# One core, conditioned ternary feed-forward layer: weights in the layout of their products, ternary weights made in place, block 0's second product over four banks

## The chip, the cores and the metric

One core of one Trainium2 chip. The time is that of the device for one execution, in microseconds. Kernels are compared by the median over their runs; the kernel before was run three times.

## The reference, cut to what matters

```
w = weights[conditions]                      # 128 batches, each picks one [64, 64] of 200
x2 = einsum('bct,bcd->bdt', x, w)            # x is [128, 64, 512]
ternarize(W): d = 0.05*max|W|; mask = |W| > d
              alpha = sum(|W| where mask) / count(mask);  Wq = alpha*sign(W)*mask
h = gelu(einsum('bsd,hd->bsh', x2, ternarize(W1)) + b1)     # W1 is [2048, 512], erf gelu
y = einsum('bsd,hd->bsh', h, ternarize(W2)) + b2            # W2 is [512, 2048]
s = max|y|/7 + 1e-8;  out = x + clip(round(y/s), -7, 7)*s   # one s for the whole tensor
```

All tensors are float32. Three maxima over whole tensors (W1, W2, y) and two counts must be known before what follows them can be computed.

## The kernel before, in words

The 8192 rows of x are 16 blocks of 512. A block goes through the **condition** product c (8 batches, two halves), the **first** product (hidden value h, 16 slices of 128, each 4 parts of T1T times 2 halves of c, so 128 matmuls of 512 columns), gelu, and the **second** product (4 row tiles of 16 slices times 2 halves, again 128 matmuls). Every float32 operand on the left is cut into a high and a low float16 half: ScalarE makes the high half as scale times value (`high_x`, `high_c`, `high_h`), VectorE the low half (`low_x`, `low_c`, `low_h`, line 742). The scales are powers of two, made from a maximum across partitions, which needs VectorE's reduction and then GpSimd's `partition_all_reduce` (`all_max`, lines 375 to 378). The ternary weights are exact in one float16.

The engines run their own lists of instructions, written by hand, and wait for each other by counted semaphores; there is no planner. PSUM is eight banks: `psH`, four for h; `psC`, two for c, the first of them also `psN` for the counts; `psY`, two for the second product and, before, for turned weights. `g` holds four slices of gelu, and also c in float32 (`cf`), so c of the next block can only be copied once all of a block's low halves are made.

The start: W1 comes as it lies in memory, with h on the partitions; eight pieces on SyncE's queue, then x of block 0. ScalarE makes |W1|, VectorE its maximum (803). On GpSimd (340 to 372) the rows to gather are computed, eight indirect loads put the condition matrices on the diagonals of `wdirect`, and identity matrices are made; W2's load waits for these gathers. After the all-reduce of W1's maximum (first use of line 378) VectorE makes `mask1` (819) and `pos1` (822). TensorE counts the mask against ones (464, `count1`) and turns the weights: `turn1` (478), 128 columns at a time, as two times positive minus mask, `turn2` (484) for W2 against an identity (all of it line 474). ScalarE copies each turned slice to its place (`store1` 615, `store2` 620). TensorE's list is at 488 to 530: turns stand `AHEAD` slices ahead of the first product of block 0, and `TURNS2` puts W2's turns in between. VectorE's list for the hidden part of block 0 is at 834 to 868: maxima of W2 (836), low halves, and four `ternary2` (759, 760). W2's alpha comes from line 873 on VectorE and the counting `Abs` with a sum on ScalarE (664). In the second product tile follows tile, over two banks, with one of them stored (747) while the other is filled. Block 1's condition is direct too (float32 x against `wdirect`, 427), its first half ahead of block 0's second product and its second half in it. From block 2 on the condition is in halves (432), and a hardware loop takes blocks 1 to 14. At the end y is rounded by the one scale, x is added, and the output is stored while x is loaded again.

## Time and profile before

| | us |
|---|---|
| median of 3 runs | 1044.91 |
| lowest, highest | 1043.93, 1045.49 |
| the profiled execution, its own time | 1044.68 |
| its span, first to last instruction | 1042.9 |
| TensorE busy in it | 939.4 |
| VectorE busy | 648.7 |
| ScalarE busy | 554.0 |
| GpSimd busy | 157.8 |

The profiled execution takes 1.8 us around its span. Busy times are sums over the span; matmul ends are modelled, so the distance between starts of stretches of matmuls is the better measure. In the rows PE is TensorE, DVE VectorE, ACT ScalarE, POOL GpSimd, SP SyncE; a q behind a name is the engine's sequencer.

### The profile page before, as it was taken

The numbers are of one execution on the slowest core, as the hardware profiler recorded it, in microseconds if no ns is written. First come the engines' busy times: TensorE is split into PE (matmuls) and PEld (weight loads), VectorE is DVE, ScalarE is ACT, GpSimd is POOL, SyncE is SP. The second block draws the span as 40 slices with busy tenths as digits, with TensorE's granted clock in tenths as the row PEclk, the third lists the DMA queues.
The fourth block names the chain that finished last, engine by engine and source line by source line (L and its number), as shares of the span: only waits on it lengthen the run. The fifth ranks groups of instructions, "written<-read, shape, count | busy, mean of one in ns | idle before, by whom it ended". The sixth has DMA issues, their size and how long they took to land.

```text
span 1042.9 us, 15013 instructions
## 1 busy us (share of the span) xinstructions
PE 939.4 (90%) x5265; PEld 449.9 (43%) x5265; DVE 648.7 (62%) x1007; ACT 554.0 (53%) x710; POOL 157.8 (15%) x213
## 2 busy tenths in 40 slices
PE   0599999999999999999999999999999999999600
PEld 0355444444444444444444444444444444444200
DVE  3499766666665657666666666566666656633492
ACT  3489282736546473827274564738282745535290
POOL 4022303030110303030302102030303021000000
PEclk9799999999999999999999999999999999999855
DMA  6510030211111211203012212111030111105899
GB/s 219 201 44 4 19 73 11 62 29 41 44 47 40 50 40 38 52 10 71 20 40 45 45 40 50 40 46 44 10 80 10 41 46 44 40 0 181 306 384 377
DMA packets 40592, 77.89 MB, mean 75 GB/s; under 512 B 3952, under 2 KB 4352, under 8 KB 40064
## 3 DMA queue, kind: packets, MB, share of 16 engines
q1 hardware_dynamic: 36304, 73.47, 24.0%
q0 software_dynamic: 4096, 3.94, 1.3%
q10 hardware_dynamic: 176, 0.27, 0.1%
q8 instruction: 9, 0.15, 0.1%
q14 instruction: 7, 0.06, 0.0%
HBM read 60.89 MB, written 16.78 MB: 74 GB/s over the span
## 4 chain that ended last, share of the span: by engine, by line
PE 77%; issue 11%; DVE 4%; ACT 3%; POOL 2%; DMA 1%; DVEq 0%; SPq 0%; POOLq 0%; ACTq 0%
PE ps L444 38%; PE ps L456 35%; PE ps L432 3%; ACT y L692 1%; PE ps L474 1%; DVE wts L960 1%; ACT y L664 1%; POOL ws L356 1%; DMA yx<-in_x 1%; DVE st L709 1%; DVE y L822 0%; DVE y L960 0%; DVE wts L819 0%; DMA condb<-in_itok_B 0%; DVE st L768 0%
## 5 line engine op out<-in xcount | busy, mean ns | idle before, releaser
L444 PE MATMUL ps<-yc,wts 128*128 128x512 f16 x2048 | 447.4, 379 | 0.6 <-ACT g L596 0.6
L456 PE MATMUL ps<-wts 128*128 128x512 f16 x1920 | 419.3, 379 | 0.7 <-ACT wts L620 0.7
L444 PEld LDWEIGHTS ps<-yc,wts 128*128 128x128 f16 x2048 | 199.6, 98 | 238.9 <-ACT g L596 1.1
L456 PEld LDWEIGHTS ps<-wts 128*128 128x128 f16 x1920 | 185.9, 98 | 220.3 <-ACT wts L620 0.9
L742 DVE SCALAR_TENSOR_TENSOR wts<-g,st,wts 128x512 f16<-128x512 f32 x256 | 186.3, 748 | 144.0 <-ACT wts L601 142.1
L596 ACT ACTIVATE g<-ps,b1t,st 128x512 f32<-128x512 f32 x256 | 197.9, 773 | 117.5 <-PE ps L444 107.4
L601 ACT ACTIVATE wts<-g,st 128x512 f16<-128x512 f32 x256 | 181.0, 713 | 0.0
L583 ACT ACTIVATE xs<-yx,st 128x2048 f16<-128x2048 f32 x28 | 56.1, 2002 | 144.3 <-DVE st L777 144.3
L378 POOL PARTITION_ALL_REDUCE st<-st x46 | 21.5, 468 | 670.3 <-DVE st L711 414.2
L356 POOL DMA_INDIRECT wg<-in_L_cond_weights,ids x112 | 106.5, 951 | 41.3 <-issue 28.6
L747 DVE SCALAR_TENSOR_TENSOR y<-ps,st,b2b 128x512 f32 (+1 forms) x56 | 41.9, 748 | 78.1 <-PE ps L456 78.0
L792 DVE SCALAR_TENSOR_TENSOR xs<-yx,st,xs 64x2048 f16<-64x2048 f32 x28 | 65.8, 2352 | 31.5 <-ACT ws L584 31.1
L768 DVE TENSOR_REDUCE st<-yx 128x1 f32<-128x2048 f32 x28 | 64.0, 2286 | 23.6 <-DMA yx<-in_x 14.3
L576 ACT ACTIVATE g<-ps,st 128x1024 f32<-128x1024 f32 x28 | 31.2, 1114 | 78.4 <-PE ps L432 65.0
L590 ACT ACTIVATE yc<-g,st 128x1024 f16<-128x1024 f32 x32 | 35.0, 1140 | 60.4 <-DVE st L719 60.4
L692 ACT ACTIVATE y<-y,st 128x2048 f32<-128x2048 f32 (+2 forms) x17 | 27.5, 1706 | 27.0 <-DVE st L944 27.0
L754 DVE TENSOR_REDUCE ymax<-y (+1 forms) x56 | 38.2, 683 | 5.2
L735 DVE SCALAR_TENSOR_TENSOR yc<-g,st,yc 128x1024 f16<-128x1024 f32 x32 | 40.7, 1311 | 0.3 <-ACT yc L590 0.3
L709 DVE TENSOR_REDUCE st<-g 128x4 f32<-128x2048 f32 x16 | 36.6, 2286 | 5.8 <-ACT g L576 5.8
L432 PEld LDWEIGHTS ps<-ws,xs 128*128 128x128 f16 x896 | 30.0, 98 | 6.6
L432 PE MATMUL ps<-ws,xs 128*128 128x64 f16 x896 | 30.7, 193 | 0.0
L536 PE MATMUL ps<-wts 128*128 128x512 f16 x128 | 27.8, 379 | 0.0
(118 smaller groups left out, 380.9 us busy)
## 6 DMA issues: line engine op xcount, KB each, us to landing
yx<-in_x SPq DMA_DIRECT2D x56, 512.0 KB, 6.0
out<-wts SPq DMA_DIRECT2D x12, 512.0 KB, 10.2
y<-in_x SPq DMA_DIRECT2D x5, 1024.0 KB, 9.6
wts<-in_x SPq DMA_DIRECT2D x10, 512.0 KB, 6.9
y<-in_L_ffn_W SPq DMA_DIRECT2D x8, 512.0 KB, 8.7
wts<-in_x SPq DMA_DIRECT2D x4, 1024.0 KB, 6.3
y<-in_L_ffn_W SPq DMA_DIRECT2D x4, 1024.0 KB, 8.0
out<-y SPq DMA_DIRECT2D x4, 1024.0 KB, 12.5
```

Source lines behind the costliest of these rows:

```text
L356: nc.gpsimd.indirect_dma_start(out=wdirect[side, j // 2, side] if direct else wg[:, j, :], out_offset=None, in_=w_rows[:, :], in_offset=ba ...
L432: last = nc.tensor.matmul(psC[:, k, j * C:(j + 1) * C], xs[:, n, tk], ws[:, a, n, :], start=(a == 0), stop=(a == 1))
L444: last = nc.tensor.matmul(psH[:, j % HB, :], T1T[:, k, j * P:(j + 1) * P], csp[:, a, k, :], start=(k == 0 and a == 0), stop=(k == KT - 1 a ...
L456: last = nc.tensor.matmul(psY[:, r % 2, :], hsp[:, a, j, r * P:(r + 1) * P], T2T[:, j, :], start=(j == 0 and a == 0), stop=(j == HT - 1 an ...
L583: nc.scalar.activation(xs[:, js, :], xd, ACT.Copy, scale=sxw[:, 0:1])
L596: nc.scalar.activation(g[:, j % HB, :], psH[:, j % HB, :], ACT.Gelu, bias=b1t[:, j:j + 1], scale=ascale).then_inc(g_made, 1)
L601: nc.scalar.activation(hsp[:, 0, j, :], g[:, j % HB, :], ACT.Copy, scale=s_h).then_inc(hhi_made, 1)
L709: lk(nc.vector.tensor_reduce(pm, cf, AX.X, ALU.max, apply_absolute_value=True))
L742: nc.vector.scalar_tensor_tensor(out=hsp[:, 1, j, :], in0=g[:, j % HB, :], scalar=s_h, in1=hsp[:, 0, j, :], op0=ALU.mult, op1=ALU.subtract ...
L747: nc.vector.scalar_tensor_tensor(out=tile_y, in0=psY[:, r % 2, :] if bank is None else bank, scalar=yscale, in1=b2b[:, :], op0=ALU.mult, o ...
L768: nc.vector.tensor_reduce(xw[:, 0:1], xd, AX.XY, ALU.max, apply_absolute_value=True)
L792: nc.vector.scalar_tensor_tensor(out=low, in0=flat(xd[C:P, :, :]), scalar=sxw[C:P, 0:1], in1=low, op0=ALU.mult, op1=ALU.subtract)
```

## The change

W1, W2 and b1 are handed over turned, each in one piece per partition in the order of its product; this rearrangement is in `kernel`, ahead of the launch. So the turns, their identities and their stores are gone. `ternary1` and `ternary2` write the float16 weights straight to `T1T` and `T2T` from W and a mask; for W1 the mask is 0.5 where |W1| is over the threshold and the weights are plus or minus 0.5, and the scale of h has a factor 2 for it; for W2 they are made as before. Counts are matmuls of mask or `neg2` against twos (`count1`, `count2`, 16 each). W2's sum of values comes from eight relu passes on ScalarE (`relu2`), and its sum of ternary values as an accumulated output of `ternary2`.

Order: x of block 0 is loaded ahead of W1, W2 follows W1 with no wait, x of block 1 behind it (in `xs`), b2 later on ScalarE's queue. The indices are computed on VectorE. Block 0 and block 1 gather with four indirect loads each into `wg`, and ScalarE spreads them (`spread_w`). The scale of block 0's c comes from the maxima of x and the gathered weights, not of c; its halves are made straight from PSUM (`high_c0`, `low_c0`). Both halves of block 1's condition stand between block 0's two products. Block 0's second product has h outermost and the four row tiles inside, over four banks (`psY0`): two of `psY`, two of `psH`. The loop over blocks 1 to 14 and the end are the same but for shifted counts and the place of each slice in `T1T`.

The core of the diff (four spaces or more of the margin are left out; unchanged lines have a blank ahead):

```
-    AHEAD = 6
...
+T1T = wts[:, 0:KT * H].rearrange("p (c k h) -> p c k h", c=WCH, k=KT)
...
-psC0 = psH[:, 0:2, :].rearrange("p i (k r) -> p (i k) r", k=KT // 2)
+psC0 = psY[:, :, :].rearrange("p i (k r) -> p (i k) r", k=KT // 2)
+psC1 = psH[:, 0:2, :].rearrange("p i (k r) -> p (i k) r", k=KT // 2)
 psN = ps[:, HB, :]
+psY0 = [psY[:, 0, :], psY[:, 1, :], psH[:, 2, :], psH[:, 3, :]]
...
+    def load_weight(to, source, pieces, loaded):
+        size = KT * H // pieces
+        for c in range(pieces):
+            part = slice(c * size, (c + 1) * size)
+            sp.dma_start(to[:, part], source[:, part]).then_inc(loaded[c], 16)
     load_direct(0)
-    sp.wait_ge(w_gathered[1], 16 * HALF)
-    for n in range(RT):
-        sp.dma_start(w2s[:, n, :], W2_v[:, n, :]).then_inc(w2_loaded[n], 16)
+    load_weight(w1s, W1.rearrange("p c k h -> p (c k h)"), LOADS, w1_loaded)
+    load_weight(w2s, W2.rearrange("p j n -> p (j n)"), WCH, w2_loaded)
+    load_direct(1)
     load_half(0, DIRECT * BB)
-    sp.wait_ge(t1_made, WCH)
-    sp.wait_ge(w1abs_made, LOADS)
-    load_direct(1)
...
+    def gather_direct(b):
+        for r in range(RT):
+            nc.gpsimd.indirect_dma_start(
+                out=wg[:, b * RT + r, :], out_offset=None, in_=w_rows[:, :],
+                in_offset=bass.IndirectOffsetOnAxis(ap=idsd[:, b, r:r + 1], axis=0)).then_inc(wd_gathered[b], 16)
+    pool.wait_ge(idx_made, 1)
+    gather_direct(0)
...
+    all_max(max1_part, 1, m1r, m1, max1_all)
+    all_max(xwb_part, 1, xwbr, xwb, xwb_all)
+    gather_direct(1)
     pool.wait_ge(sum1_part, 1)
     nc.gpsimd.partition_all_reduce(rs1r, rs1s, P, RADD).then_inc(sum1_all, 1)
+    pool.wait_ge(w_spread, DIRECT)
+    gather(DIRECT, idx[:, DIRECT * BB:(DIRECT + 1) * BB])
     all_max(max2_part, 1, mx2r, mx2, max2_all)
-    pool.wait_ge(c_made, 2)
-    gather(1, idx[:, BB:2 * BB], direct=True)
+    all_max_c(1)
+    all_max(xw_part, 1, xwr, xw, xw_all)
     pool.wait_ge(sum2_part, 1)
     nc.gpsimd.partition_all_reduce(sum2r, sum2, P, RADD).then_inc(sum2_all, 1)
+    all_max(xw_part, 2, xwr, xw, xw_all)
...
+    def count2(c):
+        for n in range(WCH):
+            last = nc.tensor.matmul(psN, twos[:, :], quarter(neg2, c, n), start=(c == 0 and n == 0),
+                                    stop=(c == WCH - 1 and n == WCH - 1))
...
+    pe.wait_ge(consts_made, 1)
+    pe.wait_ge(xdirect_loaded[0], 16)
+    pe.wait_ge(w_spread, 1)
+    condition_direct(0, 0, psC)
+    condition_direct(0, 1, psC0)
+    pe.wait_ge(c0_split, 2)
+    COUNTS = {0: (0, 1), 1: (2,), 2: (3,)}
+    for j in range(HT):
         pe.wait_ge(t1_made, j // HC + 1)
+        first(0, j, wait_bank=j >= HB, wait_c=False)
+        for c in COUNTS.get(j, ()):
+            count1(c)
+    pe.wait_ge(n_read, 1)
+    pe.wait_ge(xdirect_loaded[1], 16)
+    pe.wait_ge(w_spread, 2)
+    condition_direct(1, 0, psC)
+    pe.wait_ge(g_made, HT - 2)
+    condition_direct(1, 1, psC1)
     pe.wait_ge(c_copied, 1)
+    pe.wait_ge(g_made, HT)
+    for j in range(HT):
+        if j % HC == 0:
+            pe.wait_ge(t2_made, j // HC + 1)
+            count2(j // HC)
+        pe.wait_ge(h_split, j + 1)
+        for r in range(RT):
+            for a in range(2):
+                last = nc.tensor.matmul(psY0[r], hsp[:, a, j, r * P:(r + 1) * P], T2T[:, j, :],
+                                        start=(j == 0 and a == 0), stop=(j == HT - 1 and a == 1))
+            if j == HT - 1:
+                last.then_inc(y_summed, 1)
     pe.wait_ge(c_copied, 2)
     for j in range(HT):
+        if j in (2, 3):
+            pe.wait_ge(y_stored, j + 1)
+        first(1, j)
+    pe.wait_ge(n2_read, 1)
...
+    def high_c0(half, bank):
+        act.wait_ge(cscale_ready, 1)
+        act.wait_ge(c_made, half + 1)
+        nc.scalar.activation(csp[:, 0, :, half_rows(half)], bank, ACT.Copy, scale=s_c).then_inc(c0_hi_made, 1)
+    def spread_w(b):
+        act.wait_ge(wd_gathered[b], 16 * RT)
+        nc.scalar.activation(wdirect[0:C, :, 0:C], wg[0:C, b * RT:(b + 1) * RT, :], ACT.Copy)
+        nc.scalar.activation(wdirect[C:P, :, C:P], wg[C:P, b * RT:(b + 1) * RT, :], ACT.Copy).then_inc(w_spread, 1)
...
+    for c in range(6):
+        absolute(c)
+    act.wait_ge(diagonal_cleared, 1)
+    spread_w(0)
+    for c in range(6, LOADS):
+        absolute(c)
+    act.dma_start(b2b[:, :], b2.rearrange("(a n) -> a n", a=1).to_broadcast([P, T])).then_inc(b2_loaded, 16)
     act.wait_ge(delta1_ready, 1)
     act.wait_ge(w1abs_made, LOADS)
     relu1(0)
+    high_c0(0, psC)
+    high_c0(1, psC0)
+    for c in range(1, WCH):
+        relu1(c)
+    spread_w(1)
     act.wait_ge(relu_summed, WCH)
+    hidden(0, lambda j: None, wait_c=False)
+    act.wait_ge(delta2_ready, 1)
+    act.wait_ge(t1_made, WCH)
+    for side in range(2):
+        relu2(0, side)
     act.wait_ge(h_split, HT)
+    copy_c_direct(1, 0, psC[:, :, :])
+    copy_c_direct(1, 1, psC1)
+    for side in range(2):
+        relu2(1, side)
+    high_c(1)
+    for c in range(2, WCH):
+        for side in range(2):
+            relu2(c, side)
+    high_x(0, 0)
+    hidden(1, lambda j: high_x(1, 1) if j == 5 else None)
...
+    def low_c0(half, bank):
+        dve.wait_ge(c0_hi_made, half + 1)
+        nc.vector.scalar_tensor_tensor(out=csp[:, 1, :, half_rows(half)], in0=bank, scalar=s_c,
+                                       in1=csp[:, 0, :, half_rows(half)],
+                                       op0=ALU.mult, op1=ALU.subtract).then_inc(c0_split, 1)
...
+    dve.wait_ge(b1_loaded, 16)
+    nc.vector.tensor_reduce(xwb[:, 2:3], b1t[:, :], AX.X, ALU.max, apply_absolute_value=True)
+    dve.wait_ge(xdirect_loaded[0], 16)
+    nc.vector.tensor_reduce(xwb[:, 0:1], xdirect[0], AX.XY, ALU.max, apply_absolute_value=True)
+    def max_w1(c):
+        dve.wait_ge(w1_loaded[c], 16)
+        part = slice(c * QUARTER // 2, (c + 1) * QUARTER // 2)
+        return nc.vector.tensor_reduce(wm1[:, c:c + 1], w1s[:, part], AX.X, ALU.max, apply_absolute_value=True)
     for c in range(LOADS):
+        last = max_w1(c)
     link(last)
+    nc.vector.tensor_reduce(m1, wm1, AX.X, ALU.max).then_inc(max1_part, 1)
+    dve.wait_ge(wd_gathered[0], 16 * RT)
+    nc.vector.tensor_reduce(xwb[:, 1:2], wg[:, 0:RT, :], AX.XY, ALU.max, apply_absolute_value=True).then_inc(xwb_part, 1)
     dve.wait_ge(max1_all, 1)
+    nc.vector.tensor_scalar(dl1, m1r, THRESHOLD, None, ALU.mult)
+    link(nc.vector.tensor_scalar(nd1, m1r, -THRESHOLD, None, ALU.mult))
     dve.sem_inc(delta1_ready, 1)
+    def quarter(ap, c):
+        return ap[:, c * QUARTER:(c + 1) * QUARTER]
     def mask_w1(c):
+        dve.wait_ge(w1abs_made, 2 * c + 2)
+        nc.vector.tensor_scalar(quarter(mask1, c), quarter(w1abs, c), dl1, 0.5, ALU.is_gt, ALU.mult).then_inc(mask1_made, 1)
+    def ternary1(c):
+        dve.wait_ge(mask1_made, c + 1)
+        nc.vector.scalar_tensor_tensor(out=quarter(t1_flat, c), in0=quarter(w1s, c), scalar=dl1, in1=quarter(mask1, c),
+                                       op0=ALU.is_gt, op1=ALU.subtract).then_inc(t1_made, 1)
+    mask_w1(0)
+    dve.wait_ge(xwb_all, 1)
+    link(nc.vector.tensor_scalar(bxw0, xwbr[:, 0:2], TINY0, None, ALU.max))
+    link(nc.vector.tensor_scalar(bits(pxw0), bits(bxw0), EXPONENT, None, ALU.bitwise_and))
+    link(nc.vector.tensor_scalar(pc, pxw0[:, 0:1], float(2 * C), pxw0[:, 1:2], ALU.mult, ALU.mult))
+    link(nc.vector.reciprocal(rc, pc))
+    nc.vector.tensor_scalar(s_c, rc, TOP, None, ALU.mult).then_inc(cscale_ready, 1)
+    nc.vector.tensor_scalar(mr[:, 1:2], pc, float(2 * KT), None, ALU.mult)
+    ternary1(0)
+    dve.wait_ge(cscale_ready, 1)
+    low_c0(0, psC)
+    low_c0(1, psC0)
+    for c in range(1, WCH):
         mask_w1(c)
+    ternary1(1)
...
+    def ternary2(c):
+        link(nc.vector.tensor_scalar(quarter(neg2, c), quarter(w2s, c), nd2, None, ALU.is_lt))
+        nc.vector.scalar_tensor_tensor(out=quarter(t2_flat, c), in0=quarter(w2s, c), scalar=dl2, in1=quarter(neg2, c),
+                                       op0=ALU.is_gt, op1=ALU.subtract, accum_out=at2[:, c:c + 1]).then_inc(t2_made, 1)
+    ternary1(2)
+    low_h(0, 0)
+    ternary1(3)
+    low_h(0, 1)
+    for c in range(WCH):
+        last = max_w2(c)
+        low_h(0, 2 * c + 2)
+        if c < WCH - 1:
+            low_h(0, 2 * c + 3)
     link(last)
     nc.vector.tensor_reduce(mx2, wm2, AX.X, ALU.max).then_inc(max2_part, 1)
+    low_h(0, 9)
     dve.wait_ge(max2_all, 1)
     nc.vector.tensor_scalar(dl2, mx2r, THRESHOLD, None, ALU.mult)
     link(nc.vector.tensor_scalar(nd2, mx2r, -THRESHOLD, None, ALU.mult))
+    dve.sem_inc(delta2_ready, 1)
+    ternary2(0)
+    for j in range(10, 14):
         low_h(0, j)
+    ternary2(1)
+    for j in range(14, HT):
+        low_h(0, j)
+    max_c(1, link)
+    ternary2(2)
+    nc.vector.tensor_scalar(ph0, ph, 1.0 / TOP, None, ALU.mult)
+    scale_c(1, link)
+    scale_h(1, link)
+    low_c(1)
+    ternary2(3)
+    max_xw(0, 0, DIRECT)
     dve.wait_ge(t2_made, WCH)
+    nc.vector.tensor_reduce(sum2[:, 1:2], at2, AX.X, ALU.add)
+    dve.wait_ge(relu2_summed, 2 * WCH)
+    nc.vector.tensor_reduce(sum2[:, 0:1], rs2, AX.X, ALU.add).then_inc(sum2_part, 1)
+    scale_xw(0, 0, link)
+    dve.wait_ge(n2_counted, 1)
+    nc.vector.tensor_reduce(n2n, psN, AX.X, ALU.add).then_inc(n2_read, 1)
+    dve.wait_ge(n2_read, 1)
     dve.wait_ge(sum2_all, 1)
+    link(nc.vector.tensor_tensor(n2, n2n, sum2r[:, 1:2], ALU.add))
+    link(nc.vector.tensor_scalar(n2c, n2, 1.0, None, ALU.max))
     link(nc.vector.reciprocal(n2c, n2c))
+    link(nc.vector.scalar_tensor_tensor(out=sm2, in0=n2, scalar=dl2, in1=sum2r[:, 0:1], op0=ALU.mult, op1=ALU.add))
+    link(nc.vector.tensor_scalar(alpha2, sm2, n2c, None, ALU.mult))
+    link(nc.vector.tensor_scalar(yscale, ph0, alpha2, None, ALU.mult))
+    low_x(0, 0)
     dve.wait_ge(b2_loaded, 16)
...
+if name == "L0_ffn_W1":
+    a = _np.reshape(a, (4, 512, 4, 128)).transpose(3, 0, 2, 1)
+elif name == "L0_ffn_W2":
+    a = _np.reshape(a, (512, 16, 128)).transpose(2, 1, 0)
+elif name == "L0_ffn_b1":
+    a = _np.reshape(a, (16, 128)).transpose(1, 0)
```

## Rows read from the trace of the kernel before

**Rows 1.** The page: busy time of TensorE.

```profile
PE 939.4 (90%) x5265; PEld 449.9 (43%) x5265; DVE 648.7 (62%) x1007; ACT 554.0 (53%) x710; POOL 157.8 (15%) x213
```

**Rows 2.** Windows: stretch, length, busy time and instructions by engine, granted clock, DMA.

```profile
153.50:988.00 834.50, 827.48 (x4609) 389.29 (x4607) 508.23 (x842) 432.05 (x566) 118.80 (x158) 1.00 0.20 52
988.00:1042.90 54.90, 0.00 (x0) 0.00 (x0) 34.41 (x19) 27.49 (x16) 0.00 (x0) 0.50 0.99 373
```

**Rows 3.** Timeline of TensorE: start, us, engine, line, matmuls, idle time before.

```profile
95.72 7.08 PE L456 MATMUL ps<-wts 128*128 128x512 f16 x32 [0.69 <-ACT wts L620]
...
125.14 5.13 PE L444 MATMUL ps<-yc,wts 128*128 128x512 f16 x23
...
143.14 10.53 PE L444 MATMUL ps<-yc,wts 128*128 128x512 f16 x48 [0.57 <-ACT g L596]
153.51 1.10 PE L432 MATMUL ps<-ws,xs 128*128 128x64 f16 x32
...
183.00 27.79 PE L444 MATMUL ps<-yc,wts 128*128 128x512 f16 x128
```

**Rows 4.** Lines 378 and 356 on GpSimd: durations in ns, first and last start.

```profile
L378 POOLq MODIFY_POOL_CONFIG  x2: 11/14/16, 28.5 to 28.6; - x2
...
L356 POOL DMA_INDIRECT ws<-in_L_cond_weights,ids x16: 902/1022/2746, 15.1 to 84.8; - x16
```

**Rows 5.** Timeline of SyncE, GpSimd, VectorE and ScalarE, 6 to 60 us.

```profile
6.50 1.81 SPq L254 DMA_DIRECT2D wts<-in_x  x1
...
10.11 0.23 POOL L340 IOTA idx<- 64x128 int32 x1 [9.67 <-issue]
...
27.97 0.15 DVE L810 TENSOR_REDUCE st<-st 128x1 f32<-128x8 f32 x1
...
38.89 0.37 POOL L378 PARTITION_ALL_REDUCE st<-st  x1 [11.71 <-issue]
...
39.66 1.29 DVE L819 TENSOR_SCALAR wts<-y,st 128x2048 f16<-128x2048 f32 x1
...
56.05 0.68 DVE L843 TENSOR_REDUCE st<-ps 128x1 f32<-128x512 f32 x1
...
59.09 0.78 ACT L596 ACTIVATE g<-ps,b1t,st 128x512 f32<-128x512 f32 x1 [1.28 <-DVE st L728]
```

**Rows 6.** DMA: queue 1 from 10 to 15 us; the load of x of block 0.

```profile
q1 hardware_dynamic: 1007, 1.94, 105.4%
...
wts<-in_x SPq DMA_DIRECT2D x1, 1024.0 KB, 13.0
```

**Rows 7.** Groups of instructions by form, 0 to 153.5 us: busy us, mean ns.

```profile
L760 DVE SCALAR_TENSOR_TENSOR y<-y,st 128x2048 f16<-128x2048 f32 x4 | 9.4, 2350 | 0.1
...
L836 DVE TENSOR_REDUCE st<-y 128x1 f32<-128x2048 f32 x4 | 8.9, 2278 | 0.0
...
L633 ACT ACTIVATE wts<-y,st 128x2048 f16<-128x2048 f32 x4 | 8.0, 1992 | 21.7 <-DVEq L814 21.7
...
L759 DVE TENSOR_SCALAR y<-y,st 128x2048 f16<-128x2048 f32 x4 | 5.1, 1279 | 0.0
```

**Rows 8.** Timeline of ScalarE and VectorE: copies, low halves, the wait for W2's maximum.

```profile
51.78 2.17 ACT L590 ACTIVATE yc<-g,st 128x1024 f16<-128x1024 f32 x2
...
53.04 2.48 DVE L735 SCALAR_TENSOR_TENSOR yc<-g,st,yc 128x1024 f16<-128x1024 f32 x2 [0.30 <-ACT yc L590]
...
69.01 0.15 DVE L860 TENSOR_REDUCE st<-st 128x1 f32<-128x4 f32 x1
...
70.59 0.75 DVE L742 SCALAR_TENSOR_TENSOR wts<-g,st,wts 128x512 f16<-128x512 f32 x1 [0.30 <-DVE st L864]
...
85.98 2.09 DVE L742 SCALAR_TENSOR_TENSOR wts<-g,st,wts 128x512 f16<-128x512 f32 x3
```

**Rows 9.** Windows (as rows 2): TensorE idle, then working again.

```profile
33.80:44.60 10.80, 0.00 (x0) 0.00 (x0) 5.16 (x7) 5.00 (x6) 0.37 (x1) 0.60 0.83 253
44.60:49.50 4.90, 4.81 (x22) 2.65 (x23) 4.87 (x6) 3.23 (x4) 0.00 (x0) 0.50 0.00 0
```

More of the change, by code:

```diff
@@ L411, in _, with condition @@
         def _(pe):
[L412 to L420 removed]
+            def condition(b, half):
+                pe.wait_ge(x_split, 2 * (b - DIRECT) + half + 1)
+                pe.wait_ge(c_copied, 2 * (b - 1) + half)
                 for k in range(KT):
                     tk = slice(k * P, (k + 1) * P)
[L423 to L428 removed]
                     for j in range(HALF):
@@ L434, in condition, with condition_direct, first @@
                 last.then_inc(c_made, 1)
-            def first(b, j, wait_bank=True):
+            def condition_direct(b, half, bank):
+                for k in range(KT):
+                    for j in range(RT // 2):
+                        r = half * RT // 2 + j
+                        last = nc.tensor.matmul(bank[:, k, j * P:(j + 1) * P], xdirect[b][:, r, k * P:(k + 1) * P],
+                                                wdirect[:, r, :], start=True, stop=True)
+                last.then_inc(c_made, 1)
+            def first(b, j, wait_bank=True, wait_c=True):
                 if wait_bank:
@@ L465, in count1 @@
                 if c == WCH - 1:
                     last.then_inc(n1_counted, 1)
-            def turn(n, pieces):
-                if n >= 2:
-                    pe.wait_ge(w_stored, n - 1)
-                for q, piece in enumerate(pieces):
-                    for m, (part, factor) in enumerate(piece):
-                        last = nc.tensor.matmul(psY[:, n % 2, q * P:(q + 1) * P], part, factor[:, :],
-                                                start=(m == 0), stop=(m == len(piece) - 1))
-                last.then_inc(w_turned, 1)
@@ L525, in block_step @@
+                first(1, j)
+            pe.wait_ge(n2_read, 1)
+            def block_step(i):
+                condition(i + 1, 0)
+                second(i, 0)
+                condition(i + 1, 1)
+                second(i, 1)
                 for r in range(2, RT):
```

408 lines of the change are left out of this document (139 added, 269 removed).

## The prediction

> **What bounds the kernel now.** Read the page first: TensorE is busy 90% of the span, and no other engine comes near [rows 1]. Then the stretches: from 153.5 to 988 us it is busy 827.5 of 834.5 us at full clock, and from 988 us on it has nothing to do while the DMA engines are 99% busy [rows 2]. The loop and the end do not change in kind: the same products in the same order, the same stores. So only what lies ahead of 153.51 us, where block 2's first product starts [rows 3], can move, and each microsecond by which that product moves goes into the time. A block's hidden products, 128 matmuls, take 27.79 us with the last one's latency of some 0.15, so 0.216 us each [rows 3].
>
> Ahead of it there are four waits. (1) GpSimd's first all-reduce: its input is there at 28.1, a MODIFY_POOL_CONFIG stands at 28.5, and the reduction starts at 38.89, with 11.7 us "issue" before it [rows 4, 5]. Everything that needs W1's threshold waits. (2) Until 59.09 ScalarE's first gelu waits for the scale, which needs the counted mask (56.05) [rows 5]. (3) From there VectorE is the limit: it makes W2's ternary between the low halves of the hidden block. (4) TensorE then does block 0's second product from 95.72, and block 1's hidden product from 125.14 [rows 3].
>
> **The change, part by part**, as times on the profile's axis. Identities, turns and their stores (192 small matmuls, 32 ScalarE copies) go; their places are filled by other work, so they must not be subtracted: I follow the waits anew.
>
> *Loads.* The queue now has x of block 0 ahead of W1, and b2 behind it. Before, x and W1 together had landed at 6.50 + 13.0 = 19.5. At 1.94 MB in 5 us (0.388 MB/us) b2's 0.26 MB (128 partitions of 2 KB) is worth 0.7 us, so W1 is in at 18.8 [rows 5, 6]. VectorE's maximum of x (2.3 us) is ahead of W1's, but W1's pieces (0.52 MB) come every 1.35 us at that rate and take 1.2, so it catches up. A last eighth of 1.2 (half of L836's) and the final small reduction: 20.25. Gathers: four instead of eight, long over by then, even if GpSimd's start at 10.11 [rows 5] should belong to the engine and not to the iota. B1 comes straight into its place; its turn was hidden in this same stretch: nothing.
>
> *First all-reduce.* The configuration stands behind the wait for its input [rows 4, 5], and the new order keeps that wait. Input to start is 38.89 - 28.12 = 10.77, start to the first mask 0.77: first mask at 31.8, against 39.66. The nearest other row is GpSimd's first iota, 9.67 us idle at the start of the program [rows 5]. I take 10.8, since queue 1 is as full then as it was (105.4% at 10 to 15 us [rows 6], and 5 MB of W2 and x now follow without a pause). The Trainium skill (GPSIMD Engine Reference, Instruction dispatch) gives about 6 us for the first call to freshly loaded code; by that figure the total would be 4.8 us lower; rival B is the case beside it.
>
> *To the first product.* On VectorE: mask 1.2, six small operations at 0.19, ternary 2.27 (L760's form less its overlap), two low halves 2.5: 7.05, so 38.85 [rows 7, 8]. ScalarE's relu (2.0) and two copies (2.2) end at 36.3, beside the ternary. Block 0 no longer waits for its own maximum; the bound needs only a second all-reduce right behind the first.
>
> *To the gelu.* TensorE has idled since about 23, so it starts at half clock: in the trace the clock fell in the idle stretch 33.8 to 44.6 (mean 0.60, so some 2.2 us of it at full), and the next 4.9 us had 0.50 [rows 9]. Three hidden products and the counts, 24 + 16 = 40 matmuls, are 11.5 in 4.9 us and 28.5 x 0.216: 11.1. Count ready 50.1. From count to gelu 59.09 - 56.05 = 3.04 [rows 5]: gelu at 53.2, 5.9 earlier. VectorE's other masks and second ternary (6 us) fit under the counting.
>
> *VectorE's run in block 0.* Two ternaries of W1 2 x 2.27; four maxima of W2 4 x 2.2; sixteen low halves 16 x 0.67; two ternaries of W2 2 x 3.6 (L759 and L760, with the read of the sum); the all-reduce of W2's maximum 0.9 net of the low half beside it (69.01 to 70.59 [rows 8]); 0.3 where ScalarE's high half 13 sits behind the gelu of 14: 32.4 [rows 7, 8]. Last low half at 85.6. TensorE's 16 hidden products end by 75, condition of block 1 by 79. GpSimd's eight gathers for block 2 are moved ahead of this all-reduce: they start at about 46 and take 0.9 to 2.75 us each and 0.3 between them [rows 4], 24 us at the very worst; VectorE's maximum comes at 72.7, so they are covered.
>
> *Second product of block 0.* Its first matmul waits for a copy of c, which ScalarE makes only after all low halves; two relu passes over W2 (4.2 us) queue ahead of that copy and end at 86.0, as good as tied. Copy 1.1: TensorE starts at 87.1. It has idled 8 us; the idle stretch in the trace kept full clock for only about 2 us [rows 9], so again half clock for 4.9 us. Now 128 + 16 matmuls (counts of W2): 11.5 in 4.9, 132.5 x 0.216 = 28.6: 120.6. Ternaries 3 and 4 are ready at about 94 and 103, needed at 105 and 113. The last count (114) leads to the scale at 116, needed at 119.5: 3 us of cover. With h outermost all four tiles end together; their stores (0.75 each) free banks 2 and 3 at 122.3 and 123, where TensorE wants them at 124 and 126. Cover gone, each costs what it is late by.
>
> *Block 1.* Hidden product 27.6: block 2's product starts at 148.2, against 153.51. The 0.57 us stall ahead of 143.14 [rows 3] goes: the next x's buffer is freed by 119, so VectorE meets its data ready. TensorE is next to wait for nothing.
>
> **Sum**: 153.5 - 148.2 = 5.3 us. The profiled execution took 1044.68 (span 1042.9): 1039.4; the median of the runs is 0.23 above it: **1039.6**. In pieces: 5.9 ahead at the gelu, 8.6 at the second product, 4.5 when it ends: sixteen counts (3.5) and the half clock (2.4) give back more than the condition moved out of it returns.
>
> **Unpriced.** (a) Clock at 87.1: full would give 2.4 back, half for twice as long take 2.4; the idle row decides. (b) PSUM as an operand of the low halves: like SBUF's 1.3, at worst twice, 2.5. (c) W1's rows are 32 KB apart where they were 2 KB: rival D. (d) The 32.4 us of VectorE: 1 us either way.
>
> **Rivals.**
> A. GpSimd configures as soon as it is free (11 us), not behind the wait. The all-reduce then runs at about 21: 9.7 us more, 1030. For it: GpSimd's own work ends only just before the input comes, so the trace hardly parts the two. Against: the configuration row stands after the input, not before.
> B. The configuration is shorter than 10.8, because it is this time not behind the same traffic: half of it would be 5.4 less, 1034. For it: the iota's 9.7 is already less, with the queues filling only from 2 us. Against: the stretch is as full. The Trainium skill's 6 us (GPSIMD Engine Reference, Instruction dispatch) would land here, at 1034.8.
> C. It is longer: W2 follows W1 at once, and gathers share the queues. From 14 us on (3.2 more) the gain is under 2.1: about 1043 to 1045, no change. The rows grow with the traffic, 9.7 to 10.8, and no row shows a longer one.
> D. Slower: W1 and W2 are read with partitions 32 KB apart, and that reads slowly. All the start waits for W1's last piece, one for one. From 7.4 us late on (5.2 MB at about 250 instead of 388 GB/s) the kernel is slower; at half rate it is 13.5 us late, 1053. Against: W2's reads, 8 KB apart, filled the queues like W1's. For: nothing shown at 32 KB.
>
> **Chances.** Forecast with its bounds 0.70; the same with full clock at 87 us, 1037, 0.04; A 0.06; B 0.05; C 0.09; D 0.06. B and the clock case are faster too. A measurement of this kernel can tell about 0.2% (2.1 us) from no change. Faster by over that: 0.70 + 0.04 + 0.06 + 0.05 less 0.02 of the forecast's upper end = 0.83; within: 0.09 + 0.02 = 0.11; slower 0.06. Range: below, B and the clock are in and A is out; above, half of C is in: 1033.5 to 1044.0. Left out: A 0.06, D 0.06, some of C and the edges.
>
> **What would show it.** All-reduce start near 31.0 (A: 21; B: 25; C: over 34); first hidden product near 38.9; first gelu near 53.2; last low half of block 0 near 85.6; granted clock near 0.5 after 38.9 and after 87.1; second product 87.1 to 120.6 with no gap at bank 2 or 3; block 2's product at 148.2, and everything later shifted as a whole. Wrong if W1's last maximum is later than 21, if VectorE's run in block 0 is longer than 34 us, or if block 2's conditions and second products no longer take 29.5 us (153.51 to 183.00).

## The result and the profile after

The changed kernel takes 1029.35 us (median of 7 runs, 1027.47 to 1029.88) against 1044.65 us of the kernel before on the same chip (8 runs, 1043.82 to 1046.04). The ratio is 0.985, with an interval of 0.9839 to 0.9861. That is 15.3 us faster, where 5.3 were forecast, and the time lies below the forecast's range (1033.5 to 1044.0). In the comparisons further down the kernel before stood at 1044.67, 1044.03 and 1044.31, so a difference between kernels of two comparisons is uncertain by about half a microsecond. The profiled execution took 1028.6, its span is 1026.8, so again 1.8 us lie around it.

The page, its span and the busy time of each engine, answers to [rows 1]:

```profile
span 1026.8 us, 14562 instructions
...
PE 933.6 (91%) x5088; PEld 440.8 (43%) x5088; DVE 647.7 (63%) x1025; ACT 545.9 (53%) x688; POOL 149.3 (15%) x187
```

TensorE has 177 instructions fewer and 5.8 us less work, ScalarE and GpSimd some 8 us less each, and neither of those two is near its limit. So the 15.3 us must be looked for in the waits. The windows answer to [rows 2] and [rows 9] (length, busy time and instructions of PE, PEld, DVE, ACT and POOL, granted clock, DMA share, GB/s):

```profile
25.00:29.00 4.00, 0.02 (x1) 0.00 (x0) 4.00 (x4) 4.00 (x5) 3.44 (x2) 0.75 1.02 407
29.00:34.00 5.00, 4.88 (x12) 1.78 (x13) 5.00 (x5) 3.45 (x4) 2.53 (x1) 0.51 1.06 269
...
76.50:81.40 4.90, 4.88 (x12) 1.79 (x13) 3.93 (x5) 4.84 (x5) 1.22 (x1) 0.50 0.00 0
81.40:110.00 28.60, 28.60 (x133) 12.95 (x132) 18.94 (x39) 12.53 (x12) 0.77 (x2) 1.00 0.00 1
137.70:972.00 834.30, 827.52 (x4609) 389.07 (x4607) 507.22 (x841) 431.15 (x564) 120.23 (x158) 1.00 0.20 51
```

From block 2's first product on nothing has changed: TensorE is busy 827.5 us, as in [rows 2]. The half clock stands after both idle stretches, as the prediction had it. The timeline of TensorE up to there, which answers to [rows 3]:

```profile
29.12 3.60 PE L421 MATMUL ps<-yc,wts 128*128 128x512 f16 x8 [4.10 <-DVE yc L741]
...
44.26 16.00 PE L421 MATMUL ps<-yc,wts 128*128 128x512 f16 x66 [2.27 <-ACT g L582]
...
76.52 1.89 PE L449 MATMUL ps<-y,twos 128*128 128x512 f16 x4 [6.21 <-ACT g L552]
...
110.13 27.79 PE L421 MATMUL ps<-yc,wts 128*128 128x512 f16 x128
137.75 1.10 PE L401 MATMUL ps<-ws,xs 128*128 128x64 f16 x32
```

Block 2's first product starts at 137.75 instead of 153.51: 15.8 us earlier, which is the whole difference (the median moved by 15.3). Now GpSimd's line 355, the all-reduce (it answers to [rows 4]), and the timeline of GpSimd, VectorE and ScalarE to the first gelu (it answers to [rows 5]):

```profile
L355 POOLq MODIFY_POOL_CONFIG  x2: 11/11/11, 21.3 to 21.3; - x2
```

```profile
7.90 1.10 POOL L345 DMA_INDIRECT wg<-in_L_cond_weights,idsd  x1 [7.46 <-DVE idsd L800]
...
20.87 0.16 DVE L818 TENSOR_REDUCE st<-st 128x1 f32<-128x8 f32 x1
...
21.39 0.72 POOL L355 PARTITION_ALL_REDUCE st<-st  x2 [8.65 <-DVE st L820]
...
22.16 1.29 DVE L831 TENSOR_SCALAR y<-y,st 128x2048 f16<-128x2048 f32 x1
...
40.29 0.69 DVE L858 TENSOR_REDUCE st<-ps 128x1 f32<-128x512 f32 x1 [5.32 <-PE ps L442]
...
43.34 1.45 ACT L582 ACTIVATE g<-ps,b1t,st 128x512 f32<-128x512 f32 x2 [3.69 <-issue]
```

This is the place. The input of the first all-reduce is made at 21.0, the configuration row stands behind it at 21.3, just as it stood behind the wait before, and the reduction starts at 21.39. In the kernel before it started 10.4 us after that row [rows 4, 5]. The row is there, the gap behind it isn't.

### The profile page after: what moved, and what is told of

It reads as the page before. It is cut to its first block, busy times and chain, and to the rows that moved or that the text cites. A ratio compares the mean times of both kernels' runs of the same rounds, so it can differ in the third digit from the quotient of the medians.

```text
span 1026.8 us, 14562 instructions
## 1 busy us (share of the span) xinstructions
PE 933.6 (91%) x5088; PEld 440.8 (43%) x5088; DVE 647.7 (63%) x1025; ACT 545.9 (53%) x688; POOL 149.3 (15%) x187
## 4 chain that ended last, share of the span: by engine, by line
PE 80%; issue 8%; DVE 5%; ACT 2%; DMA 1%; SPq 0%; DVEq 0%; POOL 0%; POOLq 0%; ACTq 0%
PE ps L421 38%; PE ps L431 36%; PE ps L484 3%; PE ps L401 3%; DMA y<-in_L_ffn_W 1%; ACT y L675 1%; DVE st L871 1%; DVE wts L1009 1%; DVE wts L725 1%; DVE wts L836 1%; DVE y L1009 0%; SPq L267 0%; PE ps L449 0%; PE ps L442 0%; ACT y L615 0%
## 5 line engine op out<-in xcount | busy, mean ns | idle before, releaser
L431 PE MATMUL ps<-wts 128*128 128x512 f16 x1792 | 391.4, 379 | 0.0
L431 PEld LDWEIGHTS ps<-wts 128*128 128x128 f16 x1792 | 173.4, 98 | 204.9
L339 POOL DMA_INDIRECT wg<-in_L_cond_weights,ids x112 | 111.8, 998 | 41.5 <-issue 30.0
L576 ACT ACTIVATE yc<-g,st 128x1024 f16<-128x1024 f32 x30 | 32.8, 1140 | 58.0 <-DVE st L702 58.0
L692 DVE TENSOR_REDUCE st<-g 128x4 f32<-128x2048 f32 x15 | 34.3, 2286 | 7.7 <-ACT g L548 5.7
L718 DVE SCALAR_TENSOR_TENSOR yc<-g,st,yc 128x1024 f16<-128x1024 f32 x30 | 38.3, 1315 | 0.2 <-ACT yc L576 0.2
L484 PE MATMUL ps<-wts 128*128 128x512 f16 x128 | 30.0, 395 | 0.0
## 6 DMA issues: line engine op xcount, KB each, us to landing
y<-in_L_ffn_W SPq DMA_DIRECT2D x8, 512.0 KB, 10.8
```

Source lines behind the costliest of these rows:

```text
L339: nc.gpsimd.indirect_dma_start(out=wg[:, j, :], out_offset=None, in_=w_rows[:, :], in_offset=bass.IndirectOffsetOnAxis(ap=ids[:, j:j + 1], ...
L431: last = nc.tensor.matmul(psY[:, r % 2, :], hsp[:, a, j, r * P:(r + 1) * P], T2T[:, j, :], start=(j == 0 and a == 0), stop=(j == HT - 1 an ...
L484: last = nc.tensor.matmul(psY0[r], hsp[:, a, j, r * P:(r + 1) * P], T2T[:, j, :], start=(j == 0 and a == 0), stop=(j == HT - 1 and a == 1))
```

## The experiments

**One iota at the start.** A useless iota on GpSimd, ahead of the gathers of the changed kernel:

```
+nc.gpsimd.iota(ones[:, :].bitcast(I32), [[0, P // 2]], base=0, channel_multiplier=1)
 pool.wait_ge(idx_made, 1)
 gather_direct(0)
```

> The changed kernel with one iota on GpSimd, of no use to anyone, ahead of its gathers. Three theories on why the first all-reduce started 0.4 us after its input (21.0 to 21.39) where the kernel before needed 10.8. L: GpSimd holds one set of code at a time, which stays from one execution to the next; the all-reduce's set is still there when nothing in the program asked for another. Then this iota costs some 9.3 us at its start (iota at 10.1) and the first all-reduce 10.3 to 10.8 behind its input again: all-reduce at about 31.6, first gelu at about 53.4, total 1039.2, my blind sum. A: the set is fetched as soon as GpSimd is free, which is 16 us here after the gathers: all-reduce at about 26.5, total 1034. N: the wait had to do with traffic or with the old order: no change, 1029.4.

Measured: 1036.31 us (4 runs, ratio 0.9915, 0.9899 to 0.993), 7.0 us over the changed kernel. The configuration row of the all-reduce, and GpSimd's timeline of this kernel:

```profile
L356 POOLq MODIFY_POOL_CONFIG  x2: 11/14/16, 21.4 to 21.4; - x2
```

```profile
11.29 0.18 POOL L349 IOTA ones<- 128x64 int32 x1 [10.85 <-issue]
...
27.60 0.74 POOL L356 PARTITION_ALL_REDUCE st<-st  x2 [10.88 <-issue]
```

An operation of 0.18 us brings back both gaps: one ahead of the iota, after which the gathers are still in time, and one ahead of the all-reduce, which now starts 6.2 us after its row at 21.4. The gap is shorter than the expected 10.3 to 10.8. By its numbers this run lies nearer to theory A (all-reduce at 26.5, total 1034) than to theory L (31.6, 1039.2); the next one parts them. Theory N, no change, is out.

**The same iota at the end.** It stands behind the last all-reduce, when nothing waits for GpSimd any more, so only the next execution can feel it.

```
 nc.gpsimd.partition_all_reduce(ymr, ym, P, RMAX).then_inc(ymax_all, 1)
+nc.gpsimd.iota(ones[:, :].bitcast(I32), [[0, P // 2]], base=0, channel_multiplier=1)
```

> The changed kernel with the same iota behind GpSimd's last all-reduce, beside the 40 us of stores. Nothing in this execution stands ahead of the first all-reduce. L: the execution before left the iota's set behind, so the first all-reduce comes 10.3 to 10.8 us after its input, at 31.6, total about 1039. A: GpSimd is free at 13 and fetches then: no change at the start, 1029.4. A theory by which only a second set within one execution costs (S) says no change too, 1029.4, and says 1039 for the iota in front.

Measured: 1034.55 us (4 runs, ratio 0.9909, 0.9893 to 0.9924), 5.2 over the changed kernel. The configuration rows of the first all-reduce and of the iota, and GpSimd's timeline at both ends of one execution:

```profile
L355 POOLq MODIFY_POOL_CONFIG  x2: 12/14/17, 21.4 to 21.4; - x2
...
L388 POOLq MODIFY_POOL_CONFIG  x2: 85/85/85, 973.1 to 973.1; - x2
```

```profile
27.63 0.74 POOL L355 PARTITION_ALL_REDUCE st<-st  x2 [14.71 <-issue]
...
972.79 0.37 POOL L387 PARTITION_ALL_REDUCE st<-st  x1 [74.08 <-DVE st L990]
981.07 0.18 POOL L388 IOTA ones<- 128x64 int32 x1 [7.91 <-issue]
```

Up to 21.4 GpSimd does in this execution just what it does in the changed kernel, and behind the same row there are now 6.2 us. The only operation added comes after everything else. So L is borne out, its price apart: what an execution leaves behind reaches the next one. The theories by which nothing changes here (A, S) fall, among them the prediction's rival A: GpSimd stood free from 13 to 21.4 us, and the all-reduce starts at 27.6 as in the first experiment, where GpSimd came free 4 us later. One variant of L is not separated from it: that an execution of a program with two sets begins with neither of them, whichever came last. No run ends on the set that it starts with after using the other. Both give the same times for every kernel here.

**The kernel before, GpSimd with one set.** All of GpSimd's work that asks for the other set goes to VectorE (row numbers by a scan and a 32x32 transpose, identities by comparing a ramp with them); the turned weights, their order and W2's wait stay.

```
-nc.gpsimd.iota(idx[0:C, :], [[0, B]], base=0, channel_multiplier=1)
...
-    link(nc.gpsimd.affine_select(out=m[:, :], in_=m[:, :], compare_op=ALU.not_equal, fill=v,
+pool.wait_ge(idx_made, 1)
...
+link(nc.vector.tensor_tensor_scan(turned32[:, 32:64], ones_f[:, 0:32], ones_f[:, 0:32], base, ALU.mult, ALU.add))
+link(nc.vector.transpose(turned32[:, 0:32], turned32[:, 32:64]))
...
+nc.vector.tensor_scalar(idx[:, :], idt, float(C), pc64, ALU.mult, ALU.add).then_inc(idx_made, 1)
+for m, v in ((ident, 1.0), (ident2, 2.0), (nident, -1.0)):
+    nc.vector.tensor_scalar(m[:, :], ramp, pcol, v, ALU.is_equal, ALU.mult)
```

> The kernel before, with its weights turned by matmuls as ever, but indices and identities made on VectorE (and the ones), so that GpSimd only gathers and reduces. L: neither of GpSimd's two waits remains (9.7 ahead of the iota, 10.8 ahead of the all-reduce). W1's last maximum is at 18.1, the all-reduce at about 18.6 instead of 38.9; the maximum of c then waits for the condition product (gathers from 8.5, landed at 20.5, product until 27): 19 us of the 20.3 come through, total about 1025.5, below the changed kernel. A: fetched after the gathers, 18 to 28.5: all-reduce at 28.5, total about 1034.5. If the two waits had other causes: 1036 to 1044.

Measured: 1025.58 us (4 runs, ratio 0.9816, 0.9801 to 0.9831). This part alone is worth 19.1 us, more than the whole change. GpSimd's timeline and then TensorE's:

```profile
7.00 1.07 POOL L352 DMA_INDIRECT ws<-in_L_cond_weights,ids  x1 [0.95 <-POOL ids L347]
...
19.75 0.36 POOL L364 PARTITION_ALL_REDUCE st<-st  x1 [3.22 <-DVE st L814]
```

```profile
76.30 8.77 PE L442 MATMUL ps<-wts 128*128 128x512 f16 x32 [0.69 <-ACT wts L606]
...
107.40 27.79 PE L430 MATMUL ps<-yc,wts 128*128 128x512 f16 x128
135.03 1.10 PE L418 MATMUL ps<-ws,xs 128*128 128x64 f16 x32
```

The all-reduce moves from 38.89 [rows 5] to 19.75. Half of that, 8.7 us, is its input: it was made at 28.1, because the turn of b1 waited for identities that GpSimd made only after its first gap, and is now made at 19.4. VectorE's row of the kernel before:

```profile
27.67 0.17 DVE L807 COPY b1t<-ps 128x16 f32<-128x16 f32 x1 [9.60 <-PE ps L490]
```

The other half, 10.4, is the second gap. Against this kernel the rest of the change loses 3.8 us by the medians, of which block 2's first product shows 2.7 (137.75 against 135.03). Where: the changed kernel's first all-reduce is 1.6 later (21.39), and without the turns it has caught up at the second product (76.52 against 76.30), but then takes 33.6 us to block 1's hidden product instead of 31.1. The half clock is the smaller part of these 2.5 us, for the clock falls here too, although the turns keep TensorE at work up to 75.6. Windows of this kernel, columns as above:

```profile
75.00:76.30 1.30, 0.51 (x8) 0.25 (x5) 1.30 (x1) 1.22 (x4) 0.00 (x0) 1.00 0.00 0
76.30:81.20 4.90, 4.90 (x15) 1.91 (x16) 4.83 (x5) 4.90 (x6) 0.00 (x0) 0.65 0.00 0
```

From 76.30 to the next condition product at 84.90 its 32 matmuls take 8.6 us, 1.7 more than 32 times 0.216; the changed kernel loses 2.5 in the same way (33.6 less 144 times 0.216), so the clock makes 0.8 of the difference. The sixteen counts add 3.5, and half of block 1's condition, which stands in this stretch here and not in the changed kernel's, takes off 1.8. The next run prices the changed kernel's half clock.

**TensorE kept at work.** The changed kernel with 27 matmuls of no use (twos against T1T, into a free bank) ahead of the second product:

```
+for n in range(27):
+    nc.tensor.matmul(psY[:, 0, :], twos[:, :], t1_flat[:, 0:T], start=True, stop=True)
 pe.wait_ge(c_copied, 1)
```

> The changed kernel with 27 matmuls of no use (5.8 us) in TensorE's idle stretch ahead of block 0's second product, 70.3 to 76.5. If half clock costs what I put it at, the second product takes 31.1 us instead of 33.6 and the total falls by 2.4, to 1026.9. The rival says that the clock was not the limit there, or that the last count (VectorE's scale waits for it) or the ternary weights then are: under 1 us, 1028.5 or more.

Measured: 1027.1 us (5 runs, ratio 0.9835, 0.9821 to 0.9848), 2.25 less than the changed kernel. Windows of this kernel, columns as above:

```profile
70.30:76.50 6.20, 6.20 (x32) 2.92 (x31) 5.53 (x6) 6.20 (x8) 0.00 (x0) 1.00 0.00 0
76.50:81.40 4.90, 4.60 (x22) 2.06 (x22) 3.50 (x4) 4.90 (x5) 0.79 (x1) 1.00 0.00 0
```

From 76.5 to 81.4 the clock is 1.00 where it was 0.50, with 22 matmuls done in place of 12. The half clock costs about 2.3 us; the prediction took 2.4.

**What the other set costs: W2 held back.** From the row to the all-reduce it was 10.4 us in the kernel before [rows 4, 5] and 6.2 in the two with an iota. The next three runs ask why. First the kernel before, with W2 loaded only after the all-reduce:

```
 sp.wait_ge(w_gathered[1], 16 * HALF)
+sp.wait_ge(max1_all, 1)
```

> The kernel before, with one more wait on SyncE's queue: W2 (and x behind it) is loaded only once the first all-reduce is done, so that GpSimd's fetch of its code stands beside no weights. Theory T (the fetch took 10.3 us here and 6.2 in the two kernels with the iota because of what else the DMA engines carry): configuration row at 28.5 as before, all-reduce at 34.5 to 35.5 instead of 38.9, so the gelu at about 55; W2 then arrives from 35 to about 48, its maxima are wanted from about 60 on, so nothing else is late: 1044.7 - 4 = 1040.7. Theory K (the length depends on which code is fetched and what stood before it, not on traffic): the all-reduce stays at 38.9 and the time at 1044.7. If W2 comes too late the gain is smaller, and VectorE's wait for it shows.

Measured: 1039.24 us (4 runs, ratio 0.9947, 0.9927 to 0.9966), so 4.8 less than the 1044.03 of the kernel before in this comparison. GpSimd's timeline, and the window of the gap:

```profile
34.41 0.37 POOL L379 PARTITION_ALL_REDUCE st<-st  x1 [7.06 <-issue]
```

```profile
28.30:34.40 6.10, 5.58 (x31) 5.39 (x30) 0.00 (x0) 0.00 (x0) 0.00 (x0) 1.00 0.00 0
```

With nothing else on the DMA engines the reduction starts 5.7 us after its row (28.7) and 6.1 after its input. But busy DMA engines alone are not the reason for 10.4: with the iota at the end the gap was 6.2 at a DMA share of 1.02. What the kernel before had besides were W2's four loads, issued from 26.27 on, just before the row. The next two runs move them.

**One iota, and W2 issued late.** The first experiment again, with W2 and x of block 1 issued when W1's maximum is made:

```
+sp.wait_ge(max1_part, 1)
 load_weight(w2s, W2.rearrange("p j n -> p (j n)"), WCH, w2_loaded)
```

> e1_iota_first with W2 (and x of block 1 behind it) issued only when W1's maximum is made, at about 21, so that the fetch of the code meets a load that has just been issued, as in the kernel before, and not one that has stood in the queue since the start. Theory F (what made it 10.3 us and not 6.2 in the kernel before is the newly issued burst of 5 MB): all-reduce at 31.5 to 32 instead of 27.6, and the time 4 us above e1: 1040.3. Theory V (it is 6.2 with or without traffic, and the kernel before has something else of its own, such as the set of code that stood there): all-reduce at 27.6 and the time 1036.3, since W2's maxima are wanted only from about 50 on.

Measured: 1038.91 us (4 runs, ratio 0.9944, 0.9923 to 0.9965), 2.6 over the kernel with the iota alone. SyncE's queue, the configuration row and GpSimd:

```profile
20.76 2.08 SPq L267 DMA_DIRECT2D y<-in_L_ffn_W  x4
```

```profile
L357 POOLq MODIFY_POOL_CONFIG  x2: 12/14/17, 21.1 to 21.2; - x2
```

```profile
30.43 0.74 POOL L357 PARTITION_ALL_REDUCE st<-st  x2 [14.00 <-issue]
```

The row stands at 21.1 and the reduction starts 9.3 us later instead of 6.2, a microsecond earlier than theory F expected.

**The kernel before, W2 issued early.** The other way round, the wait for the gathers taken out, so that W2 stands in the queue from the start:

```
-sp.wait_ge(w_gathered[1], 16 * HALF)
 for n in range(RT):
     sp.dma_start(w2s[:, n, :], W2_v[:, n, :]).then_inc(w2_loaded[n], 16)
```

> The kernel before without SyncE's wait for the gathers, so that W2 follows x of block 0 in the queue from the start and no burst begins at 27. Theory F: the fetch behind the row at 28.5 takes some 6.2 us instead of 10.3, with the DMA engines as full as before: all-reduce at about 34.8 and the time 1040.6; gathers may take longer beside it (1.2 to 2.2 us instead of 0.9), so that the row itself comes up to 8 us later if all eight are slowed, and then the sum shows that and not the fetch. Theory V: 10.3 us from the row as before, 1044.7.

Measured: 1039.59 us (5 runs, ratio 0.9954, 0.9937 to 0.9971). GpSimd, and the window of the gap:

```profile
34.12 0.37 POOL L377 PARTITION_ALL_REDUCE st<-st  x1 [6.91 <-issue]
```

```profile
28.20:34.10 5.90, 5.49 (x31) 5.30 (x30) 0.00 (x0) 0.00 (x0) 0.00 (x0) 1.00 1.03 226
```

The row stands at 28.6 and the reduction starts 5.5 us later, at a DMA share of 1.03. So the gaps ahead of the first all-reduce fall in two groups. They are 5.5 to 6.2 us with no load in flight, or with W2's loads issued long before; they are 9.3 and 10.4 us where SyncE begins to issue W2's four loads just ahead of the row (20.76 for a row at 21.1, 26.27 for one at 28.5). It is not what is loaded, since W2 is in flight in both kernels with the iota first. Nor is it any load near the row: with the iota first the gap was 6.2 although SyncE issued x of block 2 up to 20.7 and ScalarE's queue b2 at 21.81, with the row at 21.4:

```profile
11.30 9.43 SPq L260 DMA_DIRECT2D yx<-in_x  x2
...
21.81 0.33 ACTq L625 DMA_DIRECT2D b2b<-in_L_ffn_b  x1
```

Why W2's loads cost 3 to 5 us when they are issued just then stays open.

**Tiles outermost.** The h-outermost order, alone undone: four tiles one after the other over the same four banks, with the counts in the first.

```
-for j in range(HT):
-    if j % HC == 0:
+for r in range(RT):
+    for j in range(HT):
+        if r == 0 and j % HC == 0:
...
```

> The changed kernel, but block 0's second product goes tile after tile over the same four banks, with the four groups of counts in the first tile. The first tile then needs all four ternary quarters of W2: at full clock it would want the third at about 81.4 and the fourth at about 85, and they are made at 83.5 and 91.5 by the profile of the changed kernel. Theory H (h outermost is what lets the product start before W2's ternary is finished): first tile stalls some 7 us in all, but it stalls where it would otherwise run at half clock, and the rest follows: 91.5 + 4 slices of the first tile (2.6 with its count) + 3 tiles (20.7) = 114.9 for its end, or up to 117.3 if the clock falls again in the stall, against 110.13: 1034.1 to 1036.5. Rival: the order costs nothing, since the ternary could come earlier or the last tile's store is then alone: 1029.4.

Measured: 1035.06 us (4 runs, ratio 0.9905, 0.9886 to 0.9924), 5.7 over the changed kernel. TensorE's timeline:

```profile
91.84 1.50 PE L449 MATMUL ps<-y,twos 128*128 128x512 f16 x4 [4.58 <-DVE wts L875]
93.13 23.88 PE L485 MATMUL ps<-wts 128*128 128x512 f16 x104
116.84 27.79 PE L421 MATMUL ps<-yc,wts 128*128 128x512 f16 x128
```

The first tile waits 4.6 us for W2's last ternary quarter, and block 1's hidden product starts 6.7 us later than at 110.13. So h outermost is worth about 6 us here: it is what lets the product begin while VectorE still makes W2's weights.

**The second product earlier.** In the changed kernel it waits until 76.5 for a copy of c (line 552). Only the counts need the bank that the copy frees, so three of them move to slice 8, behind the wait, and the fourth to slice 12:

```
-pe.wait_ge(c_copied, 1)
 pe.wait_ge(g_made, HT)
...
     if j % HC == 0:
         pe.wait_ge(t2_made, j // HC + 1)
-        count2(j // HC)
+    if j == 2 * HC:
+        pe.wait_ge(c_copied, 1)
+    for c in {2 * HC: (0, 1, 2), 3 * HC: (3,)}.get(j, ()):
+        count2(c)
```

> The changed kernel, but block 0's second product waits no longer for the copy of block 1's c (76.5): only its counts need that bank, so the first three counts stand at slice 8, behind the wait, and the fourth at slice 12. The product starts right behind block 1's condition at 70.6, at full clock because TensorE was working. It should take 144 x 0.216 = 31.1 us: end at 101.7 instead of 110.1, and the kernel 8.4 us shorter: 1021.0. Needed in time: second ternary quarter 74.1 (wanted 77.5), last low half 75.4 (wanted 96), third quarter 83.5 (wanted 86.1 and the counts first), fourth 91.5 (wanted 93.9). Rival: VectorE or ScalarE set the end of the stretch, so what TensorE wins ahead is lost in a gap before or in block 1: between 1021 and 1029, with the gap in TensorE's timeline.

Measured: 1019.69 us (5 runs, ratio 0.976, 0.9743 to 0.9776), 9.7 less than the changed kernel. TensorE's timeline:

```profile
70.72 13.99 PE L486 MATMUL ps<-wts 128*128 128x512 f16 x64
84.55 2.75 PE L449 MATMUL ps<-y,twos 128*128 128x512 f16 x12
...
101.81 27.79 PE L421 MATMUL ps<-yc,wts 128*128 128x512 f16 x128
129.44 1.10 PE L401 MATMUL ps<-ws,xs 128*128 128x64 f16 x32
```

No wait is left in it, 31.1 us in all, and block 2 starts at 129.44 instead of 137.75, 8.3 earlier, where 8.4 were expected. Against the kernel before in each comparison the gain is 9.0; what the medians show beyond 8.3 lies after block 2's start or in the spread between comparisons.

**And the clock at the first product.** The same, with 18 matmuls of zeros that fill TensorE's idle time ahead of the first hidden product:

```
+for n in range(18):
+    nc.tensor.matmul(psH[:, 3, :], twos[:, :], hsp[:, 0, HT - 1, :], start=True, stop=True)
 pe.wait_ge(c0_split, 2)
...
+nc.vector.memset(hsp[:, 0, HT - 1, :], 0.0)
 nc.vector.memset(twos[:, :], 2.0).then_inc(consts_made, 1)
```

> e7_second_early with 18 matmuls of zeros between block 0's condition and the split of its c, so that TensorE works from about 25 to 29 and reaches the first hidden product at full clock (one memset more on VectorE, before its loads are there). Theory: the granted clock at 29.1 is 1.00 instead of 0.50, the 40 matmuls to the count take 8.6 instead of 11.2 us and everything behind moves by 2.3 to 2.6, as the same fill did ahead of the second product (2.25 measured): 1018.6. Rival: VectorE's masks and ternaries (6 us under the counting) or ScalarE then limit: less than 1 us, 1020.5.

Measured: 1017.77 us (5 runs, ratio 0.9742, 0.9726 to 0.9757), the fastest of all. Windows, columns as above, and TensorE's timeline:

```profile
29.00:34.00 5.00, 5.00 (x25) 2.25 (x23) 5.00 (x5) 3.76 (x4) 2.52 (x1) 1.00 1.07 267
```

```profile
29.32 1.89 PE L421 MATMUL ps<-yc,wts 128*128 128x512 f16 x8
...
126.99 1.10 PE L401 MATMUL ps<-ws,xs 128*128 128x64 f16 x32
```

Block 2's product moves by 2.45 us, the median by 1.9. So the clock is worth about 2 us at each of the two places.

## Why the prediction was wrong

**The step that failed** is "First all-reduce": "Input to start is 38.89 - 28.12 = 10.77 ... I take 10.8". It measured 0.4 (input made at 21.0, start at 21.39). The step carried the gap over as the price of a row that the new kernel still has. In these runs the gap stands only where GpSimd changes from one set of code to the other, and the part of the change that moves the indices to VectorE and drops the identities leaves GpSimd nothing that asks for the other set, in this execution or in the one before. That was in the diff: the prediction read those edits for their busy time and their place on GpSimd, not for the kind of their operations. The kernel with an iota at the end shows it best, where an operation after everything else costs 5.2 us in the next execution. The expectation that the gap would be 10.3 to 10.8 again once the iota was back missed too: it was 6.2. In bounding the term the prediction took 10.77 and 9.67 as two neighbours of one kind, and had neither zero nor the question of when the row would cost nothing.

**The terms one by one**, forecast and measured. W1's maximum ready: 20.25, 21.0. First all-reduce: 31.0, 21.39, here 9.6 us enter. All-reduce to first hidden product: 7.9, 7.73. That product to the count: 11.1, 11.17. Count to gelu: 3.04, 3.05. VectorE's run in block 0: 32.4, 32.2 (43.17 to the last low half's end at 75.4). Second product from there: 1.5, 1.1. Its length, with half clock at its start: 33.5, 33.6. Block 1's hidden product: 27.6, 27.62. Block 2's product to the end of the span: 889.4 before, 889.05 after. These steps were each right within 0.8 us, so of the 10.45 us by which block 2's product came before its forecast (148.2, 137.75), 9.6 were there at the first all-reduce. Inside the second product W2's third and fourth ternary quarters were ready 7 and 15 us behind its start, where 7 and 16 were expected. One reading was wrong without a cost: the prediction put b1's turn at nothing, as hidden, but in the kernel before the all-reduce's input waited for just that turn (the row at 27.67 above). The sum didn't use it, since it worked out the new input time from the loads.

**The rivals.** A had the number, 1030 and an all-reduce at 21, but by luck and not for the reason: it had GpSimd fetch the code early, while free, and the row stands at 21.3, behind the wait. B had a shorter fetch, because of other traffic around it. Shorter gaps exist (5.5 to 6.2 us instead of 9.3 to 10.4), and on this kernel's queue the gap is 6.2 once one iota is added, but it had no part here, since there was no gap. The Trainium skill (GPSIMD Engine Reference, Instruction dispatch) says that MODIFY_POOL_CONFIG can bring new code in by DMA and that the first call to freshly loaded code costs about 6 us. The runs agree with that figure where no load is in flight (5.7 us with W2 held back) or W2's loads were issued long before, and go past it where they are issued just ahead of the row (10.4 in the kernel before). By it the total would have been 1034.8, which is near the 1034.55 of the changed kernel with the iota at the end; the changed kernel itself had nothing to fetch. C, a longer fetch, did not occur. D, slow reads at a stride of 32 KB, fell: x and W1 moved at 408 to 410 GB/s, and W1's last piece was there by 19.6. Of the unpriced items, (a) was half clock for 4.9 us, as taken, and (b) the low halves from PSUM took 2.47 for two, like the 2.48 from SBUF [rows 8].

**Direction and size.** Faster was given 0.83, and it was faster; the size was off by the one term that the whole start hangs on. With 0.4 in its place the prediction's own chain gives 1039.6 - 10.4 = 1029.2.

**What the parts are worth**, by the runs. GpSimd with one set: 19.1 us in the kernel before. Everything else of the change, on top of that: a net loss of 3.8 (1029.35 against 1025.58), of which 2.7 are there at block 2's product. Most of them arise in the second product: sixteen counts (3.5 at 0.216) and 0.8 of clock, less the 1.8 of half a condition product that stands elsewhere. Within this layout h outermost is worth about 6 against tiles outermost. With the wait for c removed and the clock held, the same layout gives 1017.8, 7.8 below the kernel before with GpSimd on one set (7.2 if each is taken from the kernel before of its own comparison).

## What to carry to other kernels

Before a gap behind a MODIFY_POOL_CONFIG row is carried over, list the operations of GpSimd by kind, in the whole program and around the end to the start again: in the changed kernel, where no other kind stood between, the all-reduce started 0.1 us behind the row. One cheap operation of the other kind is worth moving to another engine even where it is off the path. When TensorE waits ahead of a long product, ask for the clock behind the wait as well, and whether the wait is for the operand or only for a bank that a few of its instructions need.
